# First attention of a decoder layer: row maxima from the upper halves of two heads at a time, diagonal masks by VectorE

**Trace summary.** The page is one execution under the profiler, slowest core; times in us unless marked ns, Lnnn a source line. Parts: engine busy times, 40 slices in busy tenths (PEclk is TensorE's granted clock), DMA queues, the critical chain, the costliest instruction groups (busy, mean ns, idle before and its releaser), DMA issues.

```text
span 421.5 us, 8328 instructions; the slowest of 8 cores (410.9 to 421.5 us)
## 1 busy us (share of the span) xinstructions
PE 354.9 (84%) x2513; PEld 234.8 (56%) x2513; DVE 243.7 (58%) x500; ACT 155.1 (37%) x298; POOL 139.7 (33%) x179
## 2 busy tenths in 40 slices
PE   2979788999999969985598999999999999886061
PEld 1423346677877848763365666675666577652021
DVE  0257986665666512253558767666566667366964
ACT  2423324333333421353114343444444346515811
POOL 2338103223333384013006454464544555100020
PEclk9978999999999999888869999999999999999567
DMA  7973945555776541335554211111111200000000
GB/s 199 288 174 40 214 87 108 121 112 121 163 151 141 149 154 39 118 110 140 151 90 135 56 35 44 49 46 46 39 39 40 54 1 2 2 1 2 1 1 25
DMA packets 23338, 36.74 MB, mean 87 GB/s; under 512 B 5888, under 2 KB 13952, under 8 KB 23296
## 3 DMA queue, kind: packets, MB, share of 16 engines
q1 hardware_dynamic: 23024, 35.95, 35.4%
q10 hardware_dynamic: 272, 0.26, 0.2%
HBM read 16.84 MB, written 6.58 MB: 56 GB/s over the span
## 4 chain that ended last, share of the span: by engine, by line
PE 61%; DMA 13%; DVE 7%; issue 5%; SPq 5%; DVEq 4%; ACT 3%; ACTq 0%
PE ps L1044 10%; PE ps_o L1067 7%; DMA w2n<-in_L_ffn_w 5%; PE ps_o L1068 4%; PE ps_o L776 4%; PE ps_s L1005 3%; PE ps L904 3%; PE ps L718 3%; PE ps_s L1025 3%; PE ps_s L750 2%; DMA qk<-qk 2%; DMA wxp<-in_L_xattn_Wp 2%; DVEq L1477 2%; PE ps_o L821 2%; PE ps_s L985 2%
## 5 line engine op out<-in xcount | busy, mean ns | idle before, releaser
L1819 POOL TENSOR_TENSOR probs_lo<-probs 128x520 f16<-128x520 f32 (+2 forms) x74 | 66.8, 905 | 70.6 <-ACT probs L1306 70.5
L1306 ACT ACTIVATE probs<-ps 128x520 f32<-128x520 f32 (+1 forms) x96 | 54.5, 568 | 79.0 <-PE ps L1044 45.2
L1775 POOL TENSOR_TENSOR pl_wide<-p_wide 128x512 f16<-128x512 f32 (+1 forms) x32 | 25.9, 827 | 79.6 <-ACT p_wide L1210 79.6
L1573 DVE TENSOR_REDUCE mx_half<-ps_s 128x1 f32<-128x512 f32 x60 | 40.2, 688 | 18.6 <-PE ps_s L1005 17.0
L1044 PE MATMUL ps<-slots 128*128 128x260 f32 x192 | 50.5, 337 | 0.0
L1210 ACT ACTIVATE p_wide<-ps_s 128x512 f32<-128x512 f32 (+1 forms) x48 | 25.3, 527 | 50.4 <-PE ps_s L752 49.6
L1044 PEld LDWEIGHTS ps<-slots 128*128 128x128 f32 x192 | 31.6, 190 | 15.7 <-issue 13.0
L1380 DVE TENSOR_REDUCE mx<-ps 128x1 f32<-128x512 f32 (+1 forms) x64 | 28.1, 483 | 13.9 <-PE ps L720 13.9
L1005 PE MATMUL ps_s<-slots 128*128 128x512 f32 x60 | 27.6, 482 | 8.6 <-DMA slots<-cross_stack 4.5
L1067 PE MATMUL ps_o<-probs,vc 128*64 128x260 bf16 x128 | 33.7, 289 | 0.0
L1068 PE MATMUL ps_o<-probs_lo,vc 128*64 128x260 f16 x128 | 31.8, 272 | 0.0
(11 more groups left out here) (251 smaller groups left out, 731.1 us busy)
## 6 DMA issues: line engine op xcount, KB each, us to landing
qk<-qk SPq DMA_DIRECT2D x48, 256.0 KB, 3.5
slots<-cross_stack SPq DMA_DIRECT2D x16, 240.8 KB, 3.4
cross_stack<-stage SPq DMA_DIRECT2D x12, 256.0 KB
slots<-near_stack SPq DMA_DIRECT2D x16, 144.8 KB, 2.5
near_stack<-stage SPq DMA_DIRECT2D x6, 256.0 KB
wv<-in_L_attn_Wv SPq DMA_DIRECT2D x1, 1024.0 KB, 7.8
w1n<-in_L_ffn_w SPq DMA_DIRECT2D x1, 1024.0 KB, 14.8
wq<-in_L_attn_Wq SPq DMA_DIRECT2D x1, 1024.0 KB, 15.1
```

The source lines that it names most:

```text
L1306: eng.activation(dst, src, ACT.Exp, scale=SCALE2).then_inc(own_exped, 1)
L1573: op = eng.tensor_reduce(mx_half[:, tile, i, half:half + 1], bank, AX.X, ALU.max)
L1775: eng.tensor_tensor(pl_wide[:, s, 0:w], p_wide[:, s, 0:w], upper(p_wide[:, s, 0:w]), ALU.subtract)\
L1819: eng.tensor_tensor(probs_lo[:, t % PRING, c0:c1], probs[:, t % PRING, c0:c1], upper(probs[:, t % PRING, c0:c1]), ALU.subtract).then_inc(c ...
```

**Timings so far.**

| what | value |
|---|---|
| time, median of 3 runs | 429.87 us (428.96 to 431.04) |
| profiled execution, slowest core, first to last instruction | 421.5 us |
| the other cores' spans in it | 410.9 to 419.6 us |
| PE, PEld, DVE busy over the span | 84%, 56%, 58% |
| PE, DVE busy in 100 to 120 us | 19.11, 12.96 of 20 us |
| PE, DVE busy in 120 to 140 us | 18.92, 13.56 of 20 us |
| granted TensorE clock, 40 to 140 us | 1.00 |

**Reference program.**

```python
def _L0_attn_ref(x, Wq, Wk, Wv, Wo, bo):
    q = (x @ Wq).reshape(N, S, HEADS, HEAD_DIM).transpose(0, 2, 1, 3)
    k = (x @ Wk).reshape(N, S, HEADS, HEAD_DIM).transpose(0, 2, 1, 3)
    v = (x @ Wv).reshape(N, S, HEADS, HEAD_DIM).transpose(0, 2, 1, 3)
    logits = jnp.einsum('nhid,nhjd->nhij', q, k) * scale
    causal = 1000000000.0 * (jnp.tril(jnp.ones((S, S))) - 1.0)
    attn = jax.nn.softmax(logits + causal[None, None, :, :], axis=-1)
    out = jnp.einsum('nhij,nhjd->nhid', attn, v)
    return out.transpose(0, 2, 1, 3).reshape(N, S, HEADS * HEAD_DIM) @ Wo + bo
# reference: x = layernorm(x + attention); then a second, cross attention; then a feed-forward part
```

**Modification.** A row unit now belongs to a pair of heads, reads the projected tile `qk` directly, and multiplies only QH by KH, with 64 rows for each head. The two heads go to two different banks out of three. The causal mask of the diagonal blocks is added by VectorE in place, in PSUM, and no longer by a matmul. A pair has three row units, and one may be issued when all before it are read; before, one could be issued while the last was still being read. Their places in the loop are given by `ROW_AT`. The heads are taken in another order, so that the two heads of a tile follow each other, and the wait for `qk1` moves from the row unit to the score unit.

```diff
-WIDE_ROW_UNITS = [[(3, 0, 0), (2, 1, 0), (0, 1, 384)], [(1, 2, 0)]]
+ROW_UNITS = [[(3, 0)], [(2, 0), (0, 384)], [(1, 0)]]
+ROW_BANKS = 3
+ROW_AT = {}
+for _c in range(1, H // 2):
+    for _r, _at in enumerate([(2 * _c - 3, 1), (2 * _c - 3, 2), (2 * _c - 2, 0)]):
+        ROW_AT[_at] = (_c, _r)
...
         def wide_head(g, i):
-            return g * GRP + 2 * (i % 2) + i // 2
+            return g * GRP + i
+
+        def row_place(c, r):
+            n = WIDE_R * c + r
+            first, second = sorted((2 * n % ROW_BANKS, (2 * n + 1) % ROW_BANKS))
+            return slice(first, second + 1, second - first)
...
-            def row_unit(n, r):
-                s = n % GRP
+            def row_unit(c, r):
                 if r == 0:
-                    eng.wait_ge(loaded[s], (n // GRP + 1) * 32)
-                if n * WIDE_R + r > 1:
-                    eng.wait_ge(row_read, n * WIDE_R + r - 1)
-                for qt, bank, c in WIDE_ROW_UNITS[r]:
+                    eng.wait_ge(qk_hi, 2 * c + 2)
+                n = WIDE_R * c + r
+                if n > 0:
+                    eng.wait_ge(row_read, n)
+                for qt, at in ROW_UNITS[r]:
                     w = P * (qt + 1)
-                    eng.matmul(ps[:, bank, c:c + w], qk1[:, s, 0, qt * P:(qt + 1) * P], qk1[:, s, 1, 0:w],
-                               start=True, stop=True)
-                    mm = eng.matmul(ps[:, bank, c + qt * P:c + w], identb[:, :], mask_q[:, :],
-                                    start=False, stop=True, skip_group_check=True)
+                    for half in range(2):
+                        part = slice(64 * half, 64 * half + 64)
+                        mm = eng.matmul(ps[:, row_place(c, r), at:at + w][:, half], qk[part, c, QH, qt * P:(qt + 1) * P], qk[part, c, KH, 0:w],
+                                        start=True, stop=True)
                 mm.then_inc(row_ready, 1)

             def turn_max(n):
-                eng.wait_ge(maxed, n + 1)
+                eng.wait_ge(maxed, n // 2 + 1)
...
             def score(n, u):
                 if u == 0:
+                    eng.wait_ge(loaded[s], (n // GRP + 1) * 32)
...
             for n in range(10, N1):
-                if n in (N1 - 3, N1 - 2):
-                    for r in range(WIDE_R):
-                        row_unit(n - N1 + 3, r)
+                if n == N1 - 3:
+                    row_unit(0, 0)
+                if n == N1 - 2:
+                    row_unit(0, 1)
+                    row_unit(0, 2)
...
             turn_max(1)
-            row_unit(2, 0)
+            row_unit(1, 0)
+            row_unit(1, 1)
...
             def score_unit(t):
                 score(n, u)
-                if u == 0 and n + 2 < H:
-                    row_unit(n + 2, 1)
+                if (n, u) in ROW_AT:
+                    row_unit(*ROW_AT[n, u])
                 between(n, u)
-                if u == 2 and n + 3 < H:
-                    row_unit(n + 3, 0)
                 if u == 2 and n + 2 < H:
                     turn_max(n + 2)
...
-            def row_max(n, r):
-                eng.wait_ge(row_ready, n * WIDE_R + r + 1)
-                s = n % GRP
-                for qt, bank, c in WIDE_ROW_UNITS[r]:
-                    op = eng.tensor_reduce(mx[:, s, qt:qt + 1], ps[:, bank, c:c + P * (qt + 1)], AX.X, ALU.max)
+            def row_max(c, r):
+                eng.wait_ge(row_ready, c * WIDE_R + r + 1)
+                s = 2 * c % GRP
+                for qt, at in ROW_UNITS[r]:
+                    diag = ps[:, row_place(c, r), at + qt * P:at + (qt + 1) * P]
+                    eng.tensor_tensor(diag, diag, mask_q[:, :].unsqueeze(1).broadcast_to([P, 2, P]), ALU.add)
+                eng.drain()
+                for qt, at in ROW_UNITS[r]:
+                    op = eng.tensor_reduce(mx[:, s:s + 2, qt], ps[:, row_place(c, r), at:at + P * (qt + 1)], AX.X, ALU.max)
                 op.then_inc(row_read, 1)
                 if r == WIDE_R - 1:
-                    (negation and rest of nmx for one head s)
+                    (the same for both heads s and s + 1 in one operation each)
...
             def unit(t):                       # VectorE, in the loop
                 if u == 1 and 2 <= n < 2 + 2 * (8 - EARLY):
                     qk_low(2 * EARLY + n - 2, ps[:, 3, :])
-                if u == 0 and n + 2 < H:
-                    row_max(n + 2, 1)
-                if u == 2 and n + 3 < H:
-                    row_max(n + 3, 0)
+                if (n, u) in ROW_AT:
+                    row_max(*ROW_AT[n, u])
```

More of the change, by code:

```diff
@@ L48 @@
 WIDE_WIDTHS = [512, 512, 256]
-WIDE_ROW_UNITS = [[(3, 0, 0), (2, 1, 0), (0, 1, 384)], [(1, 2, 0)]]
-WIDE_U, WIDE_R, WIDE_LAG, WIDE_RING = len(WIDE_UNITS), len(WIDE_ROW_UNITS), 2, 4
+ROW_UNITS = [[(3, 0)], [(2, 0), (0, 384)], [(1, 0)]]
+ROW_BANKS = 3
+WIDE_U, WIDE_R, WIDE_LAG, WIDE_RING = len(WIDE_UNITS), len(ROW_UNITS), 2, 4
+ROW_AT = {}
+for _c in range(1, H // 2):
+    for _r, _at in enumerate([(2 * _c - 3, 1), (2 * _c - 3, 2), (2 * _c - 2, 0)]):
+        ROW_AT[_at] = (_c, _r)
 WIDE_BY_VECTOR = (0,)
@@ L574, in load_qk @@
             def load_qk(s, g):
-                half, c = slice(64 * (s // 2), 64 * (s // 2) + 64), 2 * g + s % 2
+                half, c = slice(64 * (s % 2), 64 * (s % 2) + 64), 2 * g + s // 2
                 for to, frm in ((qk1[0:64, s], qk[half, c, QH::2, :]), (qk1[64:128, s], qk[half, c, QL:, :])):
@@ L589, in _ @@
             eng.wait_ge(slots_ready, 1)
-            for s in (0, 2, 1, 3):
-                eng.wait_ge(p1_dve, 8 + 2 * (s % 2 + 1))
+            for s in range(GRP):
+                eng.wait_ge(p1_dve, 8 + 2 * (s // 2 + 1))
                 load_qk(s, 0)
@@ L603, in _ @@
                         eng.wait_ge(scored, (g * GRP + i + 1) * WIDE_U)
-                        eng.wait_ge(p1_dve, 8 + 2 * (2 * (g + 1) + i % 2 + 1))
+                        eng.wait_ge(p1_dve, 8 + 2 * (2 * (g + 1) + i // 2 + 1))
                         load_qk(i, g + 1)
@@ L887, in product2 @@
                     if what[0] == 0:
-                        eng.wait_ge(row_read, H * WIDE_R)
+                        eng.wait_ge(row_read, H // 2 * WIDE_R)
                         eng.wait_ge(max_kept, H)
@@ L1373, in _ @@
             eng.memset(mx_half[32 * HEADS:P, 2, 0, 1:2], NEG)
-            def row_max(n, r):
-                eng.wait_ge(row_ready, n * WIDE_R + r + 1)
-                s = n % GRP
-                for qt, bank, c in WIDE_ROW_UNITS[r]:
-                    op = eng.tensor_reduce(mx[:, s, qt:qt + 1], ps[:, bank, c:c + P * (qt + 1)], AX.X, ALU.max)
+            def row_max(c, r):
[7 more added lines that the diff above has]
+                    op = eng.tensor_reduce(mx[:, s:s + 2, qt], ps[:, row_place(c, r), at:at + P * (qt + 1)], AX.X, ALU.max)
                 op.then_inc(row_read, 1)
                 if r == WIDE_R - 1:
+                    pair = slice(s, s + 2)
                     eng.drain()
-                    eng.tensor_scalar(nmx[:, s, 0, :], mx[:, s, :], -1.0, None, ALU.mult)
+                    eng.tensor_scalar(nmx[:, pair, 0, :], mx[:, pair, :], -1.0, None, ALU.mult)
                     eng.drain()
-                    eng.scalar_tensor_tensor(out=nmx[:, s, 1, :], in0=mx[:, s, :], scalar=-1.0,
-                                             in1=nmx[:, s, 0, :].bitcast(F32), op0=ALU.mult, op1=ALU.subtract)\
+                    eng.scalar_tensor_tensor(out=nmx[:, pair, 1, :], in0=mx[:, pair, :], scalar=-1.0,
+                                             in1=nmx[:, pair, 0, :].bitcast(F32), op0=ALU.mult, op1=ALU.subtract)\
                        .then_inc(maxed, 1)
@@ L1488, in _ @@
                     quantise(*divmod(n, 3))
-                if n in (2 * EARLY - 4, 2 * EARLY - 3):
-                    for r in range(WIDE_R):
-                        row_max(n - 2 * EARLY + 4, r)
+                if n == 2 * EARLY - 4:
+                    row_max(0, 0)
+                if n == 2 * EARLY - 3:
+                    row_max(0, 1)
+                    row_max(0, 2)
                 if n == 2 * EARLY - 2:
@@ L1495, in _ @@
             keep_max(1)
-            row_max(2, 0)
+            row_max(1, 0)
+            row_max(1, 1)
             ahead = 3
```

**After the run.** Change in run time: +4.9%.

The changed kernel took 452.42 us (450.86 to 455.30), the one before 430.24 us beside it: a ratio of 1.049, 95% interval 1.040 to 1.058. It is slower by 22 us; 436 was forecast, 428 to 444.

A forecast was written before the change was run, and what follows sets the result against it. The prediction took TensorE to bound the loop of the first attention. It set 16 us of new waits against 10 saved, with the start even, and forecast 436 us, 428 to 444 (slower 0.66).

The forecast's parts named there:

- 16 us of new waits: Loop of the first attention: TensorE standing for VectorE's reads, 9 for second units, 5 for third, 2 for maxima.
- 10 us saved: Seven pairs inside the loop save 7 x 1.4 us if their 64-row products overlap; one after the other, 4.
- the start put at nothing: Start before the loop: taken as even, since the first DMA of maxima bounds it.
- the price of a wait put at its own length: Loop: new waits counted as TensorE's standing time, 16 us in all, with no term for the clock.
- 9 for the second units of the pairs: Loop: TensorE stands about 1.3 us per pair, 2.7 in two pairs with a projection between; 9 us together.
- 5 for the third: Loop, between second and third units: TensorE has 1.6 us of work and stands about 0.9 a pair; 5 us.
- 2 for the turn of the maxima: Loop: the later turn of the maxima adds 2 us of new waits.
- 2.7 forecast: Two pairs with a projection between units: unit read some 5 us after it was made, TensorE stands 2.7 us.

**Why the direction was right and the size wrong.**

**The main cause.** The row units were made to wait until VectorE had read the one before, at three places in a row of the loop, and VectorE reads longer. TensorE, which bounds this stage, stood 18.8 us for those reads (7.5 us ahead of the loop, 11.3 in it; mean of the cores) where the kernel before stood 0.6, and its granted clock fell behind the waits. With the units at every second place and nothing else but VectorE's order changed, the waits in the loop fell to 0.5 us, the granted clock rose from 0.91 (0.77 on the slowest core) to 0.98, the loop took 87.0 us instead of 103.0 in the first run and 98.8 in a repeat (83.3 before the change), and the ratio to the kernel before was 1.030 instead of 1.049 and 1.059. No run gave TensorE a second unit in flight with the places as changed, so what the handshake alone costs is not shown.

The forecast was 16 us of new waits less 10 us saved, with nothing for the start. Three steps of it failed: the start put at nothing, the 10 us, and the price of a wait put at its own length.

**The waits in the loop: right.** The forecast put 16 us of new waits there: 9 for the second units of the pairs, 5 for the third, 2 for the turn of the maxima. One core showed 8.7, 2.7 and 5.1 us, 16.5 together (0.4 before). That the sum fits so closely is in part luck, since the third units cost less than forecast and the turn more. The long ones are where they were put: at the two places where a projection stands between two units TensorE stood 2.6 us, with 2.7 forecast; on another core a unit was read to its end 5.9 us after it was started.

The Trainium skill, in "TensorEngine Tiling (Array Packing)", section "PSUM Bottleneck", says: "Tiling speeds up TensorE but not PSUM evacuation". This trace agrees: two 512-column products of 64 rows take 0.43 us to the next matmul's start side by side and 0.54 one after the other with 128 rows, while VectorE needs 0.43 and 1.23 us to add and reduce them, and the 1.23 for 1,024 columns is little under the 1.38 that two reductions of 512 took before.

**The start taken as even: wrong, 9.5 us.** The forecast held that the first DMA of maxima bounds the start. But a unit covers two heads, so VectorE now does both heads' additions and reductions before the first maxima can be turned, and the next pair's units stand behind the first's. TensorE waited 7.5 us there, its clock fell to 0.50 for 10 to 16 us where it had not fallen before, and the first weighing came at 75.4 us instead of 65.9. With one unit ahead of each of the last projections it came 4.0 us earlier than in the changed kernel beside it, but the time then was 1.030 of before, as with the loop's units spread alone. By the traces most of the 3% that were left lies in the start: with the loop's units spread, the first weighing came 9.0 us later than before and the loop was 3.7 us longer. That an edit of the start wins this back is not shown.

**The saving of 10 us: mis-sized, about 4.5.** The forecast had a pair's products at about 0.8 us if two run side by side, from 2.2. At full clock they took 1.18 us (0.43, 0.43 and 0.32 for the three units), because side by side they save only 0.3 us over one after the other (1.46); and each unit started 0.12 us later behind the matmul ahead of it than a unit of 128 rows did. On one core that had the full clock through the loop, TensorE was busy 75.6 us there, against 80.3 before: 4.7 saved. Part of that uncovered waits: with the units spread, idle time in the loop grew by 5.4 us, with 7.5 us of waits ahead of the turn of the maxima. 2.8 of these were for VectorE's subtraction of a projection (four times), a time that TensorE had filled with a row unit of 0.87 us before; 3.9 were for the maxima themselves, and fell to 0.3 when TensorE added the masks again. So with the units spread, the masks moved to VectorE saved TensorE 3.7 us of work in the loop and cost it 4.9 us of standing.

**The clock: left out.** The forecast priced waits as standing time only. On one core idle time in the loop grew by 12.5 us, and TensorE was busy 4.9 us longer than in the kernel with spread units, with about as many matmuls (82.8 at a clock of 0.91 against 77.9 at 0.98). Its two dips to 0.50 (1.2 GHz) in the loop began at 94.9 and 112.0 us, and its two waits of 2.6 us ended at 94.9 and 112.2. In the repeat every core had two such waits in the loop, and within 0.4 us of the end of each a dip to 0.50 began. On the slowest core of that run it was 12.6 us longer, at 0.77; but that core had 0.81 through most of the loop, which the repeat did not have with the same waits, so this part is not shown to come from the change. Theories that the half-filled rows bring the lower clock, or VectorE's additions most of the loss, did not stand: with 128 rows the clock was 0.83 between 100 and 140 us and the ratio 1.057; with the masks given back to TensorE the waits were still 11.8 us and the ratio 1.047.

The Trainium skill, in "TensorE: Matmul & The Clock Gate", section "HAM oscillation — how this bites in real kernels", describes how gaps in TensorE's work bring the slow clock back, so that the work behind them runs slow. That the clock here rose as soon as the waits were gone agrees with it.

Together, in the repeat, which had no 0.81 (means of the cores): the first weighing came 9.2 us later than before (75.1 against 65.9). The loop took 15.5 us longer (98.8 against 83.3), 14.3 of it idle time of TensorE (17.7 against 3.4) and 1.2 busy time (81.2 against 80.0), in which some 4.5 us saved and, by the difference, some 5.7 us of lower clock stand against each other. What follows the loop was 1.6 us shorter. The loop was forecast at 6 us longer and the start at nothing.

**What to carry to other kernels.**

When a change makes a producer's unit larger and lets only one be in flight, count, place by place, the producer's work between two units against the consumer's whole read, with what stands ahead of it in the consumer's queue: a projection between two units helped TensorE here and still held VectorE back. Work that is taken off the bounding engine is saved only where no wait stands behind it, and work that it hands to the engine it waits for may come back as a wait. And if that engine is TensorE, a wait costs more than its length when the granted clock falls behind it: look at the clock of the same stretch before and after.

**What the runs showed that was not expected.**

In the first run of the changed kernel four cores were granted 0.81 for 121 to 129 us in all, cores 0 and 1 of one die and 4 and 5 of the other, while the other two cores of either die were granted none of it, but 1.00 with dips. The kernel before had 0.81 for 12 to 30 us on every core of its profiled execution. In that of the repeat of the changed kernel no core was granted 0.81, and the ratio to before was larger still (1.059 against 1.049).

All six kernels with 64-row or paired units had the granted clock at 0.50, the lower of its two levels (1.2 GHz), for longer than the kernel before: 43 to 80 us of the whole run on each core, against 36 to 45.
